# Adjacency blocks, products and turns two rounds of the count matrix sooner in a four-layer graph network

## The edit

The places of adjacency, products, turns and `window_out` in the loop over the rounds are counted from two rounds earlier on all three engines, and the loops run two rounds longer for them. The rounds themselves, the stores and the loads of SyncE are as before. Two small tiles (`spread16`, `breaks`) move to other columns of `qkv`, behind the first adjacency buffer, as that buffer is now written sooner.

```diff
+EARLY = 2
...
-        spread16 = temp((P + 32) * HEADS // 2).bitcast(F16)
...
-        breaks = temp(2 * (P + 2)).bitcast(F16).rearrange("p (c e) -> p c e", c=4)
...
-        assert tm[0] <= UNTIL_TABLES
+        assert tm[0] <= NPAD
+        tm[0] = NPAD
+        spread16 = temp((P + 32) * HEADS // 2).bitcast(F16)
+        breaks = temp(2 * (P + 2)).bitcast(F16).rearrange("p (c e) -> p c e", c=4)
+        assert tm[0] <= UNTIL_TABLES + NS
...
 VectorE
-            for r in range(ROUNDS):
-                if r >= PAIRS:
-                    v.wait_ge(sem("selected"), r + 1 - PAIRS)
-                onehots_of(lanes16[r % PAIRS], P, fine_src, r)
-                onehots_of(places16[r % PAIRS], GW, fine_idx, r).then_inc(sem("selectors_made"), 1)
-                beside_round(r)
-                w, past = divmod(r - LEAD, WROUNDS)
+            for r in range(ROUNDS + EARLY):
+                if r < ROUNDS:
+                    if r >= PAIRS:
+                        v.wait_ge(sem("selected"), r + 1 - PAIRS)
+                    onehots_of(lanes16[r % PAIRS], P, fine_src, r)
+                    onehots_of(places16[r % PAIRS], GW, fine_idx, r).then_inc(sem("selectors_made"), 1)
+                    beside_round(r)
+                w, past = divmod(r - LEAD + EARLY, WROUNDS)
                 if past == 0 and w > LAG:
                     window_out(w - LAG - 1)
                 if past in (1, 2) and w >= 2:
                     if past == 1 and w >= 4:
                         v.wait_ge(sem("z_mm"), w - 3)
                     adjacency(v, w - 2, sem("a0_made"), past - 1)
-            window_out(NW - 4)
-            for w in (NW - 2, NW - 1):
-                v.wait_ge(sem("z_mm"), w - 1)
-                for part in range(2):
-                    adjacency(v, w, sem("a0_made"), part)
-                window_out(w - 1)
-            window_out(NW - 1)
+            v.wait_ge(sem("z_mm"), NW - 2)
+            for part in range(2):
+                adjacency(v, NW - 1, sem("a0_made"), part)
+            for w in range(NW - 3, NW):
+                window_out(w)
...
 ScalarE
+            for r in range(ROUNDS + EARLY):
+                if r < ROUNDS:
+                    copy_round(r)
                 beside_round(r)
-                w, past = divmod(r - LEAD, WROUNDS)
+                w, past = divmod(r - LEAD + EARLY, WROUNDS)
                 if past == 3 and w > LAG:
                     turned_window(w - LAG - 1)
-            for w in range(NW - 4, NW):
+            for w in range(NW - 3, NW):
                 turned_window(w)
...
 TensorE
+            for r in range(ROUNDS + EARLY):
+                if r < ROUNDS:
+                    add_round(r)
+                w, past = divmod(r - LEAD + EARLY, WROUNDS)
                 if w >= LAG:
                     multiply_blocks(w - LAG, SPLIT[past])
                 if past == 1 and w > LAG:
                     turn_window(w - LAG - 1)
-            multiply_blocks(NW - 3, range(NW))
-            turn_window(NW - 4)
             multiply_blocks(NW - 2, range(NW))
             turn_window(NW - 3)
```

More of the change, by code:

```diff
@@ L1766, in _, with copy_round @@
             half_regs = [a.alloc_register(f"half{i}") for i in range(LOOK)]
-            for r in range(ROUNDS):
+            def copy_round(r):
                 if r * PER % PS == 0:
@@ L2087, in _, with add_round @@
             column_regs = [pe.alloc_register(f"fine{i}") for i in range(LOOK * PER)]
-            for r in range(ROUNDS):
+            def add_round(r):
                 if r * PER % PS == 0:
```

## The program it belongs to

```python
h = jnp.maximum(_layernorm(x, axis=-1), 0.0)
agg = jax.ops.segment_sum(h[src], dst, num_segments=x.shape[0])
z = jax.nn.relu((agg + h) @ W1 + b1) @ W2 + b2
mean = jnp.mean(z, axis=0)
var = jnp.mean(jnp.square(z - mean), axis=0)
x = x + (z - mean) * jax.lax.rsqrt(var + BN_EPS) * gamma + beta + h
# then an attention layer, a GCN layer and a layer with edge features
```

## Where the time went without the edit

| | us |
|---|---|
| median of 3 runs | 1938.96 (1934.46 to 1946.04) |
| the profiled execution | 1946.16 |
| its span | 1944.6 |

### Profiler output for the unedited kernel

The page is one execution under the profiler, slowest core; times in us unless marked ns, Lnnn a source line. Parts: engine busy times, 40 slices in busy tenths (PEclk is TensorE's granted clock), DMA queues, the critical chain, the costliest instruction groups (busy, mean ns, idle before and its releaser), DMA issues.

```text
span 1944.6 us, 42306 instructions
## 1 busy us (share of the span) xinstructions
PE 1674.9 (86%) x12235; PEld 1535.1 (79%) x12236; DVE 1381.6 (71%) x3104; ACT 586.5 (30%) x1339; POOL 840.1 (43%) x888
## 2 busy tenths in 40 slices
PE   4756999996699999999999849599979988888886
PEld 2444888885599899998998837499978888888885
DVE  5896888857668758586587473977677766777774
ACT  1355333335135435354354125300011111111112
POOL 1000000001777777777677101000067777777772
PEclk9755999998559769698598579799989999999998
DMA  3223555532445445454442010044344444444442
GB/s 100 85 84 119 170 167 167 167 110 74 121 124 134 131 116 136 123 137 130 111 127 82 1 58 1 1 130 142 116 116 123 117 114 117 119 116 117 120 116 65
DMA packets 192117, 214.15 MB, mean 110 GB/s; under 512 B 34532, under 2 KB 170854, under 8 KB 192006
## 3 DMA queue, kind: packets, MB, share of 16 engines
q1 hardware_dynamic: 158566, 129.77, 22.7%
q0 software_dynamic: 33440, 82.96, 15.7%
HBM read 174.80 MB, written 37.81 MB: 109 GB/s over the span
## 4 chain that ended last, share of the span: by engine, by line
PE 51%; POOL 18%; issue 13%; DVE 12%; DMA 4%; ACT 2%; DVEq 0%; POOLq 0%; SPq 0%; ACTq 0%
POOL gath L756 13%; PE ps L2189 9%; PE ps L2098 7%; PE ps L2076 7%; PE ps L2271 6%; PE ps L2153 6%; PE ps L2193 3%; PE ps L2192 3%; DMA gath<-h_rows,idx_stage 2%; POOL gath L741 2%; POOL scratch L741 2%; DVE onehot L1209 2%; PE ps L2250 1%; DVE stat L848 1%; PE ps L2243 1%
## 5 line engine op out<-in xcount | busy, mean ns | idle before, releaser
L756 POOL DMA_INDIRECT gath<-h_rows,idx_stage x385 | 377.4, 980 | 341.2 <-DMA h_rows<-h 224.1
L741 POOL DMA_INDIRECT gath<-qv_rows,idx_stage x220 | 216.2, 983 | 431.9 <-DMA qv_rows<-qkv 358.5
L2282 PE MATMUL ps<-h,scratch 128*128 128x128 f32 x2750 | 325.9, 280 | 4.3 <-DVE scratch L1646 3.9
L2282 PEld LDWEIGHTS ps<-h,scratch 128*128 128x128 f32 x2750 | 321.4, 197 | 5.4 <-DVE scratch L1646 4.8
L1646 DVE TENSOR_TENSOR scratch<-score,ps 128x3200 f32<-128x3200 f32 x55 | 191.7, 3487 | 85.9 <-PE ps L2297 82.5
L741 POOL DMA_INDIRECT scratch<-qv_rows,idx_stage x220 | 211.3, 960 | 74.3 <-issue 61.4
L1776 ACT ACTIVATE qkv<-ps 128x800 uint16 x152 | 127.2, 837 | 223.6 <-PE ps L2098 223.6
L1873 ACT ACTIVATE gath<-gath 128x512 f32<-128x512 f32 x110 | 69.0, 630 | 394.5 <-DVE gath L1670 388.7
L2153 PE MATMUL ps<-qkv,hT 128*128 x880 | 165.2, 346 | 21.1 <-DVE hT L1352 20.7
L2297 PE MATMUL ps<-onehot,gath 128*128 128x128 f32 x880 | 124.7, 292 | 59.7 <-DVE onehot L880 38.3
L1209 DVE TENSOR_TENSOR onehot<-iota,score 128x1024 f16<-128x1024 f16 (+1 forms) x254 | 151.4, 637 | 19.0 <-PE ps L2098 17.3
(11 more groups left out here) (336 smaller groups left out, 2746.1 us busy)
## 6 DMA issues: line engine op xcount, KB each, us to landing
gath<-sums_rows SPq DMA_DIRECT2D x200, 200.0 KB, 2.9
sums_rows<-qkv SPq DMA_DIRECT2D x152, 200.0 KB, 1.9
gath<-in_edge_attr SPq DMA_DIRECT2D x440, 64.0 KB
score<-dst_rows SPq DMA_DIRECT2D x110, 128.0 KB
gath<-h_rows,idx_stage POOLq DMA_INDIRECT x385
gath<-qv_rows,idx_stage POOLq DMA_INDIRECT x220
scratch<-qv_rows,idx_stage POOLq DMA_INDIRECT x220
score<-edge_src SPq DMA_DIRECT2D x55, 64.0 KB, 3.1
```

What stands on the lines that cost most here:

```text
L741: pool.indirect_dma_start(of_group(j)[:, u, :], None, qv_rows[:, :], bass.IndirectOffsetOnAxis(ap=idx_stage[:, j // RING, i:i + 1], axis=0 ...
L756: pool.indirect_dma_start(gath[:, i, 0:width], None, table[:, :], bass.IndirectOffsetOnAxis(ap=idx_stage[:, j // RING, i:i + 1], axis=0)). ...
L2282: i = pe.matmul(ps[:, B7:B7 + D], sel_home[home][:, b * P:(b + 1) * P], h[:, b, :], start=b == 0, stop=b == NW - 1)
```

## On the chip

Change in run time: +2.5%.

| | before | after |
|---|---|---|
| median, us | 1938.51 (6 runs, 1933.01 to 1946.27) | 1991.71 (6 runs, 1982.06 to 1997.73) |
| span of the profiled execution, us | 1944.6 | 1995.1 |

The ratio after to before is 1.0251, with a 95% interval of 1.0222 to 1.0280, which is a cost of about 49 us; the two medians stand 53.2 us apart. The forecast was a loss of 31 us, with a range that ended at 1987 us.

A forecast was written before the change was run, and what follows sets the result against it. The prediction took TensorE to set the pace, 99% busy at 9.8 us a window, with VectorE barely ahead. 1939 us plus 34 us of stalls minus 1 us of gain was trimmed to 1970 us, range 1948 to 1987 us.

The forecast's parts named there:

- 1.7 us a window: VectorE's wait for the load at the moved adjacency, 2.3 us less 0.6 us, in about 20 windows: 34 us.
- landing time: A window's loads, started at 355.50, land near 361.0, from 5.6 us between first issue and line 542.
- for slack and that offset: 0.6 us off the 2.3 us wait, for slack and because the stall delays the next load by nearly as much.
- The slack: VectorE barely ahead of TensorE: a round's last selector is ready 0.16 us before PE starts on it.
- trimmed its sum: The sum 1939 + 34 - 1 was lowered to 1970 us, since the landing time in full rounds was only inferred.
- 20 windows: The stall applies to about 20 windows, as the first ones wait for the load before the change already.
- The case of 4.5 us: If a load needs 4.5 us instead of 5.6 us, the stall is 1.2 us and the loss about 14 us.
- The gain side: Some 3 us of PE products move from behind the last round into half-empty rounds before 196 us; at most 1 us gained.

## Afterwards

### Why the prediction was right in direction and mechanism and too small in size

**What costs the time.** The forecast said that the loads stay where they are, that adjacency two rounds sooner comes before its data, and that VectorE's wait there stalls TensorE in every window. That is what happened. With the change VectorE waits for a load in 22 windows (38.4 us in all), and the kernel takes 1991.7 us instead of 1938.5. When the kernel before was left as it was and only its loads were issued two rounds later, it took 1987.5 us, beside 1939.8 us. When the change was kept and its loads were made ready in time (issued two rounds sooner and taken from rows stored long before, so that the right counts are left out), it took 1936.2 us. So the loss comes from the short distance between load and use, and not from the new order of products and turns.

**The step that failed: 1.7 us a window.** The forecast took the gap between the landing time of a window's loads and the new place of its first difference (the first of VectorE's two adjacency operations), 2.3 us, and took off 0.6 us, "for slack and that offset". Measured were 2.09 us a window. Its own rows give 2.4 to 2.5 us for the first figure (355.50 + 5.6 = 361.1 against 358.6), so 0.3 to 0.4 us came off and not 0.6. The slack, too, had been read from one round: there the selectors were ready 0.16 us before their products (359.46 and 359.62), but for the next round of the same trace 1.4 us before (360.55 and 361.99). The deduction need not be guessed. Load, difference, selectors, eight products, copy and next load form a closed loop, and its length is the period: 11.76 us by the rows of one turn, 11.85 us on the mean of 21 windows (first differences at 207.66 and 456.50 us). Before, the same 21 windows went from 206.52 to 411.56 us, 9.76 us each. The stall is thus 2.09 us a window, and 21 times that is 43.8 us, not 34. All the parts of the loop could have been read from the trace before: 5.6 us for the load, 1.82 for the difference, 1.2 for the selectors, 1.1 for the products, and about 2.1 from there through the copy to the next load (from 352.31 + 1.14 = 353.45 to 355.50 us), 11.8 us together.

**Terms that were missing or trimmed.** The remaining 4.2 us of the 48.0 us in this stretch lie at its ends: 2.7 us before the first and behind the last of those windows, and 1.5 us in the last product, which took 7.40 us instead of 5.85. The forecast also trimmed its sum from 1972 to 1970 us, counted 20 windows instead of 21, and allowed a gain of 1 us, each towards a smaller loss. Together: 31 us forecast, 9.8 more in the loop, 4.2 at the ends, 1 for the gain and 2 for the trimming make the 48.0 us of the stretch. The measured median, 1991.7 us, lies 5 us above the end of the range.

**The landing time held.** The time from the first issue of a load to the start of the difference had been taken from a load in the emptier rounds, 5.6 us; in the full rounds it measured 5.57 us. The case of 4.5 us, for which the forecast also named a price, did not occur. In the Trainium skill, DMA: Bandwidth & Descriptors, section "Anatomy of one DMA — SWDGE (gpsimd) path", a transfer is put at 2.0 us plus its bytes at 436 GB/s; that is for transfers that GpSimd issues, while SyncE issues these. If the four loads of 204,800 bytes are put through that fit as one transfer, an estimate by that page is 3.9 us. The trace of this case has 5.57 us from the first issue to the start of the difference, of which 1.94 us are the four issues, and the measured figure is the one that counts here.

**The gain side.** The forecast allowed 1 us, since the end hangs on the last load. With the loads made ready in time the change gained nothing that can be measured (ratio 0.9973, 0.9937 to 1.0009). TensorE had finished the moved products at 419.99 us and then idled for 2.97 us before the last window.

**The lower clock is mostly a result.** After the change TensorE's granted clock was 0.91 between 300 and 360 us, between its levels of 2.4 and 1.2 GHz, and all products with h took 175.9 us instead of 161.4. But the loop keeps its length where the clock stays at 2.4 GHz. Between 385.48 and 408.79 us three first differences follow each other at 11.67 and 11.64 us, and the busy times of the changed kernel over these two turns show a clock of 1.00:

```profile
385.48:408.79 23.31, 20.26 (x171) 17.54 (x171) 16.53 (x25) 7.04 (x10) 0.00 (x0) 1.00 0.46 147
```

By these turns the clock has at most the rest up to the mean of 11.85 us, about 0.2 us a window, and in one long turn of 12.67 us (361.24 to 373.91) the clock was 1.00 as well. Of the large products only the last one costs time beyond that, 1.5 us. With the loads made ready in time the clock was 1.00 again between 300 and 360 us.

**What the weaker experiments add.** With each load issued ahead of the next round's store the changed kernel took 1969.7 us: VectorE then waited in only 8 of 16 windows, but the stores behind the loads held ScalarE for 7.2 us in 160. With everything one round sooner instead of two it took 1953.3 us, where none or half of the loss had been expected; the traced execution had 7 waits for a load instead of 22. The slack of one round is gone as well, but no wait stands in every window.

### What to carry to other kernels

Before a consumer is moved ahead in program order, look up how long ago its data was asked for, and move the request with it. If the request itself waits, through other engines, for something that stands behind the consumer, add up one whole turn, from request to next request: when it is longer than the period of the busiest engine, take it as the new period and take nothing off. Here the rows before gave 11.8 us, and 11.85 were measured. Work moved out of a tail gains only if the tail waits for that engine, and not for a last load.

### What the runs showed of the hardware that was not expected

- A short idle of TensorE can slow the product behind it. Below are the timeline of the changed kernel at the end of the stretch, and that of the changed kernel with each load issued ahead of the next round's store. The first line of each is the turn of a finished window, before which TensorE idled, and the second is the last product with h.

```profile
469.15 0.33 PE L1898 MATMUL ps<-ident,scratch 128*128 128x128 f32 x1 [2.73 <-DVE count L1220]
...
469.31 7.40 PE L2083 MATMUL ps<-h,qkv 128*128 128x129 f32 x50
```

```profile
448.32 0.33 PE L1897 MATMUL ps<-ident,scratch 128*128 128x128 f32 x1 [2.57 <-DVE count L1219]
...
448.49 5.75 PE L2082 MATMUL ps<-h,qkv 128*128 128x129 f32 x50
```

The same 50 matrix instructions took 7.40 us behind an idle time of 2.73 us, and 5.75 us behind one of 2.57 us; before the change they took 5.85. In the two other runs with such an idle time (2.97 us with the loads made ready in time, 3.30 us with everything one round sooner) they took 7.39 and 7.40 us. The granted clock of the changed kernel was 1.00 from 465 to 469 us and 0.70 from 469 to 473 us. In the two others it was 0.59 (423 to 427 us) and 0.63 (430 to 434 us), and in the run with 5.75 us it stayed at 1.00. Four executions don't tell whether the length of the idle time decides or something else. The Trainium skill, TensorE: Matmul & The Clock Gate, section "HAM oscillation — how this bites in real kernels", describes waits for transfers between groups of products that send TensorE back to its lower clock; in three of the four traces the granted clock falls so behind the wait, in the fourth it does not.

- The clock in the looped rounds was below 1.00 in most stretches (0.97 from 240 to 300 us, 0.91 from 300 to 360), although PE was busy for 87% and 86% of the time; slower groups of products appear between full-speed ones. The timeline after has in one window a slow and a fast group of the same 12 instructions:

```profile
356.21 2.40 PE L2083 MATMUL ps<-h,qkv 128*128 128x129 f32 x12
...
361.17 1.57 PE L2083 MATMUL ps<-h,qkv 128*128 128x129 f32 x12
```
